# Attention and experts in one kernel: products with the values on four quadrants of TensorE, and biases carried in row 127 of the weights

## What was changed

Part one, the quadrants of TensorE. In `attend` each 64x64 product now takes its operands from rows `64 * (hp ^ s)` and writes to rows `64 * hp`: the four products of a column of heads (s, hp) use all four combinations of row half and column half, where before they used two. The heads of the second segment are swapped on the way (the banks of the scores, the rows of `values`). The outputs of one job are spread over two banks, `ps_t` and `ps_o`, by segment, so that `attend` waits until the transposed probabilities of the next job have been copied out of `ps_t`, and the transposes wait until the outputs have been copied. The persistent part of the projection is two matmuls of 64 columns of weights where it was one of 128. The transposed `x1` and the gate logits move to the bank of the values and are copied out by ACT between two exponentials.

Part two, the biases. Row 127 of an expert's weights is subtracted from its other rows, and the bias takes its place; row 127 of the transposed `x1` is a constant 1. The bf16 matmul that put the bias into each bank is left out.

```diff
         def attend(o, i):
                 for c in range(CH):
                     for s in range(SEGS):
                         for hp in range(2):
-                            rows = slice(DH * hp, DH * hp + DH)
-                            last = mm(ps_o[rows, 0, P * c + SEG * s:P * c + SEG * s + SEG],
-                                      values[rows, i, s, c, :],
+                            rows = slice(SEG * (hp ^ s), SEG * (hp ^ s) + SEG)
+                            last = mm(ps_out[DH * hp:DH * hp + DH, 1 - s, c, :], values[rows, i, s, c, :],
                                       probT_seg[rows, i % 2, c, SEG * s:SEG * s + SEG], start=True, stop=True,
                                       skip_group_check=True)
...
-                            mm(score[cols, b, :, 0:SEG], identb_sb[rows, rows],
+                            mm(score[cols, b ^ s, :, 0:SEG], identb_sb[rows, rows],
...
-                                last = mm(score[cols, hp, c, :], qT[h][rows, c, tok:tok + SEG],
+                                last = mm(score[cols, hp ^ s, c, :], qT[h][rows, c, tok:tok + SEG],
...
                     wait(pe, t_copied, n - 1)
-                    if pair(g, u - 1, AT_X1) and u:
-                        group, b = pair(g, u - 1, AT_X1)
-                        pe.wait_ge(x1_split, 2 * group + b + 1)
-                    if pair(g, u - 1, AT_GATE) and u:
-                        group, b = pair(g, u - 1, AT_GATE)
-                        pe.wait_ge(logit_copied, 2 * group + b + 1)
+                    wait(pe, o_copied, n - 2)
                     transpose_probs(n - 1, (u - 1) % JOBS)
...
-                    wait_apart(pe, t_copied, o + 1, (ld["ident"], 16))
-                    wait(pe, o_copied, o)
+                    wait_apart(pe, t_copied, n if inside(n - 1) else LAST, (ld["ident"], 16))
...
         def project_out(p, i):
-                mm(dst, probT_pm[:, i % 4, :], pmv_out[:, h, :], start=h == 0 and t == 0, stop=False,
-                   skip_group_check=True)
+                for s in range(SEGS):
+                    cols = slice(SEG * s, SEG * s + SEG)
+                    mm(ps_p[cols, 0, P * t:P * t + P], probT_pm[:, i % 4, cols], pmv_out[:, s, h, :],
+                       start=h == 0 and t == 0, stop=False, skip_group_check=True)
...
         def experts(group, j, weighed):
-                mm(bank, pick_sb[:, :], bias_rows[:, cols], start=True, stop=False)
-                mm(bank, x1T_hi[:, t, :], exp_hi[:, cols], start=False, stop=False)
+                mm(bank, x1T_hi[:, t, :], exp_hi[:, cols], start=True, stop=False)
...
         # ACT: the exponentials of a step
                     for i in range(HALF):
+                        if i == MID and pair(g, u, AT_X1):
+                            copy_x1(*pair(g, u, AT_X1))
+                        if i == MID and pair(g, u, AT_GATE):
+                            copy_gate(*pair(g, u, AT_GATE))
...
         def round_x1(group, b):
-                act.wait_ge(x1T_ready, 2 * group + b + 1)
-                nc.scalar.copy(x1T_hi[:, 2 * b:2 * b + 2, :].rearrange("p t q -> p (t q)"), ps_x1T
-                               ).then_inc(x1_rounded, 1)
+                act.wait_ge(x1T_copied, 2 * group + b + 1)
+                nc.scalar.copy(x1T_hi[0:TOP, 2 * b:2 * b + 2, :], x1T[0:TOP, :, :]).then_inc(x1_rounded, 1)
...
         # PE: q, k and v of job n+6, in a step with a transpose of x1 or a gate: the values last
-                        values_of(m, i)
+                        late = pair(g, u, AT_X1) or pair(g, u, AT_GATE)
+                        if not late:
+                            values_of(m, i)
                         project(m, i, 1)
+                        if pair(g, u, AT_X1):
+                            group, b = pair(g, u, AT_X1)
+                            pe.wait_ge(x1T_copied, 2 * group + b + 1)
+                        if pair(g, u, AT_GATE):
+                            group, b = pair(g, u, AT_GATE)
+                            pe.wait_ge(gate_copied, 2 * group + b + 1)
+                        if late:
+                            values_of(m, i)
...
         # DVE, once, with group 0: split_bias (three steps) is left out
             def split_experts():
-                dve.wait_ge(ld["exp"], 16)
+                dve.wait_ge(ld["exp"], 48)
+                nc.vector.tensor_tensor(exp_raw[0:TOP, :], exp_raw[0:TOP, :], exp_last[0:TOP, :], ALU.subtract
+                                        ).then_inc(exp_based, 1)
```

More of the change, by code:

```diff
@@ L31 @@
 MOVES = 8
+MID = 5
 QUAD = 4 * P
-ROWB = DIM + EXPERTS
+TOP = DIM - 1
 KINDS = (0, 1, 3, 2)
@@ L57, in post_norm_layer @@
         wout_sb = sb("wout_sb", [P, 2 * CH, DIM])
-        pmv_out = sb("pmv_out", [P, 2, DIM])
+        pmv_out = sb("pmv_out", [P, SEGS, 2, DIM])
         gate_sb = sb("gate_sb", [P, EXPERTS])
@@ L65, in post_norm_layer @@
         pmk_sb = sb("pmk_sb", [P, 2 * CH, PM])
-        pmv_sb = sb("pmv_sb", [P, 2 * CH, 2 * PM])
+        pmv_sb = sb("pmv_sb", [P, 2 * CH, 2, PM])
+        pmv_swap = sb("pmv_swap", [P, 2 * CH, 2, PM])
         mask_sb = sb("mask_sb", [P, 4 * SEG], BF16)
@@ L69, in post_norm_layer @@
         identb_sb = sb("identb_sb", [P, P], BF16)
[L70 to L74, removed]
+        exp_last = sb("exp_last", [P, EXPERTS * DIM])
+        gate_last = sb("gate_last", [P, EXPERTS])
+        row_bias_sb = sb("row_bias_sb", [P, DIM])
         zero = sb("zero", [P, 1])
@@ L114, in post_norm_layer @@
         x1 = sb("x1", [P, TILES, DIM])
+        x1T = sb("x1T", [P, 2, P])
         x1T_hi = sb("x1T_hi", [P, TILES, P], F32R)
         x1T_lo = sb("x1T_lo", [P, TILES, P], F32R)
+        gate_out = sb("gate_out", [P, 2, EXPERTS])
         logit = sb("logit", [P, 2, EXPERTS])
@@ L139, in post_norm_layer @@
         ps_s = psum("ps_s", 2)
-        ps_t = psum("ps_t", 1)
-        ps_o = psum("ps_o", 1)
+        ps_to = psum("ps_to", 2)
         ps_p = psum("ps_p", 1)
         score = ps_s[:, :, 0:4 * KEYS].rearrange("p b (i k) -> p b i k", k=KEYS)
-        ps_x1T = ps_t[:, 0, 0:2 * P]
-        ps_gate = ps_t[:, 0, 2 * P:2 * P + 2 * EXPERTS]
+        ps_t, ps_o = ps_to[:, 0:1, :], ps_to[:, 1:2, :]
+        ps_out = ps_to[:, :, 0:CH * SEG].rearrange("p b (c q) -> p b c q", q=SEG)
+        ps_x1T = ps_v[:, 0, 0:2 * P]
+        ps_gate = ps_v[:, 0, 2 * P:2 * P + 2 * EXPERTS]
         ld = {k: sem(f"ld_{k}") for k in ("wqk0", "wqk1", "wqk23", "wv", "wout", "exp", "gate", "norm", "pmk", "pmv",
-                                          "mask", "ident", "identb", "pick", "row_bias", "exp_bias")}
+                                          "mask", "ident", "identb", "row_bias")}
         pm_placed = sem("pm_placed")
@@ L161, in post_norm_layer @@
         exp_split = sem("exp_split")
-        bias_step = sem("bias_step")
-        bias_zeroed = sem("bias_zeroed")
-        bias_set = sem("bias_set")
+        exp_based = sem("exp_based")
+        gate_based = sem("gate_based")
+        ones_set = sem("ones_set")
         pmv_mult = sem("pmv_mult")
+        pmv_swapped = sem("pmv_swapped")
         pmv_set = sem("pmv_set")
@@ L194, in post_norm_layer @@
         t_copied = sem("t_copied")
+        pm_copied = sem("pm_copied")
         o_ready = sem("o_ready")
@@ L205, in post_norm_layer @@
         x1T_ready = sem("x1T_ready")
+        x1T_copied = sem("x1T_copied")
         x1_rounded = sem("x1_rounded")
@@ L208, in post_norm_layer @@
         gate_ready = sem("gate_ready")
+        gate_copied = sem("gate_copied")
         logit_copied = sem("logit_copied")
@@ L340, in load_experts @@
             def load_experts():
-                sp.dma_start(row_bias_sb[:, :], row_bias.to_broadcast([P, ROWB])).then_inc(ld["row_bias"], 16)
-                sp.dma_start(exp_raw.rearrange("p (e n) -> p e n", n=DIM), expert_w.rearrange("e d n -> d e n")
-                             ).then_inc(ld["exp"], 16)
-                sp.dma_start(bias_raw[:, :], expert_bias.to_broadcast([96, EXPERTS * DIM])).then_inc(ld["exp_bias"], 16)
-                sp.dma_start(pick_sb[:, :], pick).then_inc(ld["pick"], 16)
-                sp.dma_start(gate_sb[:, :], gate_w).then_inc(ld["gate"], 16)
+                sp.dma_start(row_bias_sb[:, :], row_bias[:, 0:DIM].to_broadcast([P, DIM])).then_inc(ld["row_bias"], 16)
+                sp.dma_start(exp_raw.rearrange("p (e n) -> p e n", n=DIM)[0:TOP, :, :],
+                             expert_w[:, 0:TOP, :].rearrange("e d n -> d e n")).then_inc(ld["exp"], 16)
+                sp.dma_start(exp_last[0:TOP, :].rearrange("p (e n) -> p e n", n=DIM),
+                             expert_w[:, TOP:DIM, :].rearrange("e d n -> d e n").to_broadcast([TOP, EXPERTS, DIM])
+                             ).then_inc(ld["exp"], 16)
+                sp.dma_start(exp_raw[TOP:P, :], expert_bias).then_inc(ld["exp"], 16)
+                sp.dma_start(gate_sb[0:TOP, :], gate_w[0:TOP, :]).then_inc(ld["gate"], 16)
```

(88 more changed lines are left out.)

5 lines of the change are left out of this document (2 added, 3 removed).

## The computation

```python
x = seq                                              # (4, 1024, 128) fp32
xn = rmsnorm(x, norm_w); q, k, v = split(xn @ w_qkv) # 16 heads of 64
q, k = rope(q), rope(k)
# segments of 64 tokens; 16 persistent keys and values (pm_k, pm_v) in front of each
scores = einsum('bhid,bhjd->bhij', q_s, k_s) * scale # causal within the segment, pm always seen
out = einsum('bhij,bhjd->bhid', softmax(scores), v_s) @ w_out + b_out
x = layernorm(x + out)
g = softmax(x @ gate_w + gate_b); g = g * (g >= 0.1); g = g / sum(g)
y = sum over 8 experts of g[:, e] * (x @ expert_w[e] + expert_b[e])
return layernorm(x + y)
```

## The kernel as it stood

| | before |
|---|---|
| median of 3 runs | 534.32 us (532.66 to 534.53) |
| profiled execution: its own time, its span | 533.35 us, 531.5 us |
| PE busy | 473.4 us (89%) |
| DVE busy | 382.9 us (72%) |
| ACT busy | 371.3 us (70%) |
| POOL busy | 359.2 us (68%) |
| mean granted TensorE clock | 0.974 of full |
| chain that ended last | PE 46%, DVE 14%, POOL 11%, ACT 9%, issue 9%, SPq 5%, DMA 4% |

### Its profile

How to read it: one execution, slowest core, us unless ns; L and a number is a source line. 1 busy time by engine, 2 the same in 40 slices (tenths; PEclk the granted TensorE clock), 3 DMA queues, 4 the chain that set the end, 5 groups by cost and what they waited for, 6 DMA issues and landing times.

```text
span 531.5 us, 17937 instructions
## 1 busy us (share of the span) xinstructions
PE 473.4 (89%) x6320; PEld 386.8 (73%) x6320; DVE 382.9 (72%) x950; ACT 371.3 (70%) x1635; POOL 359.2 (68%) x457
## 2 busy tenths in 40 slices
PE   1947888989999999999999999999999999888772
PEld 0535677768887888788887888788878888677651
DVE  4944598666778877688776788687777887754575
ACT  4357777877788777787787787887787777677210
POOL 2635646666778787867787786877786777744444
PEclk9987999999999999999999999999999999999966
DMA  7244533434333433333343333333333332310001
GB/s 210 73 102 117 140 102 75 101 83 109 77 98 85 107 76 91 95 88 99 90 102 79 101 87 94 89 107 78 88 96 85 102 94 72 81 49 10 13 1 30
DMA packets 104183, 46.19 MB, mean 87 GB/s; under 512 B 76496, under 2 KB 95440, under 8 KB 104112
## 3 DMA queue, kind: packets, MB, share of 16 engines
q1 hardware_dynamic: 104112, 45.19, 33.1%
HBM read 9.77 MB, written 2.10 MB: 22 GB/s over the span
## 4 chain that ended last, share of the span: by engine, by line
PE 46%; DVE 14%; POOL 11%; ACT 9%; issue 9%; SPq 5%; DMA 4%; POOLq 0%; DVEq 0%; ACTq 0%
PE ps_o L1035 6%; ACT prob L571 6%; DVE prod L807 6%; PE ps_p L1025 5%; SPq L384 4%; PE ps_t L1010 4%; PE ps_qk L965 4%; PE ps_s L1069 4%; PE ps_qk L967 3%; PE ps_qk L966 3%; DMA x_in<-in_x 3%; POOL roped L480 3%; POOL roped L486 2%; POOL prob_seg L422 2%; DVE z L763 2%
## 5 line engine op out<-in xcount | busy, mean ns | idle before, releaser
L571 ACT ACTIVATE prob<-ps_s,neg_max 128x80 f32<-128x80 f32 x512 | 160.2, 354 | 4.0 <-DVE neg_max L829 4.0
L807 DVE TENSOR_TENSOR prod<-ps_qk,angle 128x512 f32<-128x512 f32 x248 | 155.8, 680 | 8.7 <-PE ps_qk L967 8.0
L480 POOL TENSOR_TENSOR roped<-prod 128x512 f32<-128x512 f32 x64 | 82.4, 1288 | 102.9 <-DVE prod L807 102.8
L586 ACT COPY values<-ps_v 64x256 f32<-64x256 f32 x256 | 94.0, 367 | 38.3 <-PE ps_v L953 35.2
L571 ACT ACTIVATION_READ_ACCUMULATOR prob<-ps_s,neg_max 128x1 f32 x512 | 119.8, 234 | 0.0
L829 DVE TENSOR_REDUCE neg_max<-ps_s 128x8 f32<-128x640 f32 x64 | 52.5, 820 | 57.5 <-PE ps_s L1069 57.3
L422 POOL TENSOR_TENSOR prob_seg<-prob,rden 128x512 f32<-128x512 f32 x64 | 66.9, 1045 | 29.0 <-DVE rden L868 29.0
L486 POOL TENSOR_TENSOR roped<-prod 128x512 f32<-128x512 f32 x64 | 82.9, 1295 | 0.0
L519 ACT COPY probT_seg<-ps_t 128x512 f32<-128x512 f32 x64 | 37.5, 586 | 62.5 <-PE ps_v L1014 62.3
L1035 PE MATMUL ps_o<-probT_seg,values 64*64 64x64 f32 x2048 | 73.5, 221 | 0.1
L1035 PEld LDWEIGHTS ps_o<-probT_seg,values 64*64 64x64 f32 x2048 | 64.7, 134 | 7.9 <-issue 0.3
(11 more groups left out here) (116 smaller groups left out, 905.4 us busy)
## 6 DMA issues: line engine op xcount, KB each, us to landing
kT<-roped SPq DMA_DIRECT2D x256, 64.0 KB, 2.1
qT<-roped SPq DMA_DIRECT2D x252, 64.0 KB, 2.0
x_in<-in_x SPq DMA_DIRECT2D x8, 256.0 KB, 2.9
x_res<-in_x SPq DMA_DIRECT2D x8, 256.0 KB, 3.1
out_dram<-r_x SPq DMA_DIRECT2D x16, 128.0 KB, 1.9
angle<-in_cos SPq DMA_DIRECT2D x16, 64.0 KB, 2.2
angle<-in_sin SPq DMA_DIRECT2D x16, 64.0 KB, 2.5
qT<-in_wqk SPq DMA_DIRECT2D x2, 256.0 KB, 5.6
```

Source lines behind the costliest of these rows:

```text
L480: pool.tensor_tensor(roped[:, q, 0, :], prod[:, r, 0, :], prod[:, r, 1, :], ALU.subtract).then_inc(add_done[0], 1)
L571: last = nc.scalar.activation(prob[:, r, i, :], score[:, i % 2, i // 2, :], ACT.Exp, bias=neg_max[:, r, i:i + 1], accum_out=den[:, r, i:i ...
L586: last = nc.scalar.copy(values[DH * hp:DH * hp + DH, (u + LEAD_QK) % JOBS, s, :, :].rearrange("p c d -> p (c d)"), ps_v[SEG * s:SEG * s + ...
L807: last = nc.vector.tensor_tensor(prod[:, r, k, :].rearrange("p (t q) -> p t q", q=P), bank[:, part, :].rearrange("p (t q) -> p t q", q=P), ...
```

## On the chip

The kernel now needs 12.1% more time.

| | before | after |
|---|---|---|
| median | 534.4 us (532.66 to 534.53) | 598.33 us (596.92 to 601.65) |
| ratio of after to before | | 1.121, 95% interval 1.116 to 1.127 |
| profiled execution: its own time, its span | 533.35 us, 531.5 us | 597.37 us, 595.6 us |
| mean granted TensorE clock | 0.974 | 0.929 |

What follows compares the result with a forecast made beforehand. TensorE was taken to bound a little over half of the time. Savings of 0.79 us a step, on some four of a group's eight, gave 25 us over eight groups: 534.3 - 25 + 1 = 510 us, range 499 to 522 us.

Steps and rivals of the forecast that it cites:

- Four quadrants take the products from 1.08 to 0.55 us a step: The 32 products with the values in a step: 1.08 us on two quadrants, 0.55 us expected, 0.53 us less.
- The bias matmul gives back about 0.26 us a step: Leaving out the bias matmul saves 0.33 us at most, about 0.26 us if the next matmul keeps the type switch.
- One short matmul more in each projection, at worst 0.1 us: The matmul added in each projection costs 0.1 us at worst; all added work enters the sum as 1 us.
- ScalarE's copies between exponentials are mostly beside the chain: ACT's added copies between exponentials, in four steps of eight, take an estimated 0.3 us each, mostly off the chain.
- The new wait of the products is covered by the projection: Value products wait for the copy of the next probabilities; the projection standing between hides this, so no cost was counted.
- Its rival at 543 us: Four quadrants give nothing, shared banks stall TensorE: 0.26 us won, about 0.4 us lost in 64 steps; slower had 0.03.

## Review

### Why the prediction was wrong

The forecast was 510 us, 24 us faster than before; measured were 598.3 us, 64 us slower. **The main cause is two loads over 127 partitions, which the prediction didn't look at; they account for 42.4 us of the 64 us.** The change loads rows 0 to 126 of the expert weights, and a copy of row 127 for 127 partitions, each 508 KB (lines that the diff above leaves out). Each ran at 22 GB/s, the issues behind them lasted 23.6 and 23.9 us, and SyncE, which issues all moves of q and k, was held behind them from 49 to 97 us. PE waited 47.1 us in one piece. With the loads over 128 partitions, the same broadcast and the bias rows written a step later, the kernel took 555.9 us instead of 598.3 us; with the one load of the kernel before split into 127 and 1, and nothing else changed, that kernel went from 533.9 to 558.2 us. The Trainium skill has the rule: by "DMA: Bandwidth & Descriptors", section "Why a DMA increments its semaphore by 16 and not by 1", such a DMA uses the largest number of engines up to 16 that divides the slowest dimension of both its source and its destination, and 127 partitions give one engine. The trace agrees in the rate, 22 GB/s with 127 partitions and up to 342 GB/s in the same stretch with 128, beside other traffic, and in the mean busy share of the 16 engines, 0.07 with nothing else to move; the engines were not told apart here.

Without these loads the forecast would still have been wrong: 555.9 us is 22 us slower than before, because the rearrangement around the products cost more than it gave.

Step by step, in the order of the prediction:

- **Four quadrants take the products from 1.08 to 0.55 us a step**: right in kind, too large. They took 0.62 us by the chain. The forecast scaled the score products down from 0.61 us, but in most steps of the kernel before those took 0.55 us with 80 columns; so the number of columns alone doesn't give the time, and what does is open. With two quadrants again (the heads unswapped, the loads over 128 partitions, everything else kept), the kernel took 11.7 us more; the term was 17 us (4 of 8 steps, 0.53 us).
- **The bias matmul gives back about 0.26 us a step** (8 us in all): wrong. It was longer for standing first in its run of full matmuls, and the next matmul took that place over: 0.12 us by the chains. The biases in row 127 by themselves brought nothing (533.5 us against 533.8 us).
- **One short matmul more in each projection, at worst 0.1 us** (about 1 us in the sum): wrong, by more than three times for each and by ten in the sum. It takes 0.34 us more from the last transpose to the products: at each change of the form of the tiles (128 to 64 columns and back) the weight loads stand idle. Put back to one matmul in a kernel with two quadrants, the kernel took 11.1 us less, nearly what the quadrants bring. This is the larger part of why PE's busy time didn't fall (473.4 and 471.4 us): the split added 18.4 us to it where the quadrants took 21.3 us off. "TensorEngine Tiling (Array Packing)" of the Trainium skill, section "Key Properties", states it: "Changing tiling mode (not just tile) drains the TensorE." The trace agrees as far as it goes: the weight loads of the full matmuls behind the split start after 0.18 us of idle time in each of 64 steps, and after none with one matmul.
- **ScalarE's copies between exponentials are mostly beside the chain**: wrong. It was priced by the copy's length, not by what it waits for. The copy of the gate logits stood between the fifth and sixth exponential and waited for matmuls that PE makes later, 16.7 us in 16 waits; moved behind the exponentials it made the kernel 9.7 us faster.
- **The new wait of the products is covered by the projection**: nearly right. With own banks for outputs and transposes, and two quadrants, the kernel took 2.8 us less, within the noise. With four quadrants the products still waited for ScalarE's copy, 4.4 us in 6 waits, which no run prices.
- **Not in the sum at all**: x1 and the gate logits in the bank of the values, with the values made last in those steps, more copies on ScalarE and a second set of persistent values, 10.5 us together (543.9 us with them, 533.5 us without). Which of these it is stays open; the chain shows the late values holding up the next transpose.

The runs, laid end to end, are the whole path from 533.8 to 598.3 us:

| step | time | difference |
|---|---|---|
| before | 533.8 | |
| biases in row 127, loads over 128 | 533.5 | -0.3 |
| x1 and gate logits in the values' bank, late values, their copies, second set of persistent values | 543.9 | +10.5 |
| persistent part in two 64-column matmuls | 555.1 | +11.1 |
| transposes and outputs share two banks | 557.8 | +2.8 |
| four quadrants instead of two | 546.2 | -11.7 |
| gate logits copied amid the exponentials | 555.9 | +9.7 |
| expert and gate loads over 127 partitions | 598.3 | +42.4 |

The differences of 0.3 and 2.8 us are within what the medians are uncertain by; the others are not. Each holds at its place in this row of kernels; in another order they may differ. So the prediction named a real gain and missed that the rearrangement made for it (10.5 + 11.1 + 2.8 us, and 9.7 us for where a copy was put) costs more than it gives. It gave a slower kernel a chance of 0.03. Its rival at 543 us was of the right sign and the wrong kind: there the quadrants gave nothing and PE waited for ScalarE in each step; here they gave 11.7 us and other things cost more.

### What to carry to other kernels

Read the loads of a change as closely as its matmuls: count the partitions of each DMA, since 127 instead of 128 cost 24 us in an otherwise unchanged kernel (no other count was measured), and look at the issue behind a DMA in the queue, where the time shows. Price a copy inserted into a busy engine's sequence by when its input is ready, not by its length. And price a matmul at the edge of a run of another tile form with the change of form: removing one there returns little (0.12 of 0.33 us here), adding one of a third form costs two changes of form (0.34 us).

### What was not expected of the hardware

- A DMA that moves slowly doesn't show in its own issue: the load over 127 partitions took 0.35 us to issue, and the next one, of a single partition, 25.78 us. Why the sequencer is held there is not shown.
- PE's clock fell with the stall. From 73 to 97 us, with PE idle, half the full clock was granted, and it stayed there after work began again (columns: stretch, length, busy of PE, PEld, DVE, ACT, POOL, clock, DMA share, GB/s):

```profile
60.00:72.00 12.00, 5.27 (x58) 3.81 (x58) 3.42 (x6) 5.92 (x25) 4.83 (x5) 0.95 0.08 23
73.00:97.00 24.00, 0.00 (x0) 0.00 (x0) 0.00 (x0) 0.00 (x0) 0.00 (x0) 0.50 0.07 22
...
112.00:116.00 4.00, 3.39 (x46) 2.59 (x46) 1.83 (x3) 0.60 (x2) 0.00 (x0) 0.50 0.55 161
```

The first score products after the stall took 1.11 us at 1.2 GHz; in the steady part they take 0.55 us at 2.4 GHz.
